# Fixed expert slots that load their rows after 24 of 32 tiles are scattered, with five shared units ahead of the slots and three behind

## What was changed

- Shared units ahead of the slots: 5 instead of 6; behind them: 3 instead of 2.
- For each expert VectorE compares the number of rows that the first 24 tiles give it with 256. A fixed slot's load waits for 48 scatters if there are at least 256, else for 64. A found slot's load waits for 64, as before.
- GpSimd waits, ahead of the scatter of tile 24, until the 48 scatters before it have landed.
- The first four slots' rows are loaded ahead of the found slots' weights; buffers for those weights: 4 instead of 5.
- In a unit, TensorE transposes the sums of the unit before ahead of its own down, and VectorE copies them ahead of the subtractions of `h_lo`.
- The load of `got2` waits for the last slot instead of the last unit, and chunk by chunk for the shared units that still read that storage.

```diff
-    WBUF = 5
+    WBUF = 4
-    BEFORE = SHARED - 2
+    AHEAD = 5
+    EARLY = 3
+    LATE_FROM = GROUPS[EARLY][0]
+    MOST = 16 * 2 * LATE_FROM
+    ALL = 16 * 2 * NT
...
                 at = e * TS if d is None else sp.value_load(slot_row[0:1, d:d + 1], min_val=0, max_val=XROWS - ROWS)
+                if d is None:
+                    landed = sp.value_load(need[0:1, e:e + 1], min_val=MOST, max_val=ALL)
+                    sp.wait_ge(scattered, landed)
+                else:
+                    sp.wait_ge(scattered, ALL)
...
+            sp.wait_ge(need_ready, 1)
+            sp.wait_ge(scattered, MOST)
+            for s in range(XBUF):
+                load_rows(s)
             sp.wait_ge(w_split, SPLITS)
             sp.wait_ge(slots_ready, 1)
             for d in range(OWN):
                 load_weights(d)
-            sp.wait_ge(scattered, 16 * 2 * NT)
-            for s in range(XBUF + 2):
+            for s in range(XBUF, XBUF + 2):
                 load_rows(s)
...
+                    if to is got2 and c >= AHEAD:
+                        sp.wait_ge(g_ready, FIRST_PIECE[unit_of_chunk(c) + 1])
...
-            sp.wait_ge(y_ready, UNITS)
+            sp.wait_ge(y_ready, unit_of(SLOTS))
...
+                if i == LATE_FROM:
+                    pool.wait_ge(scattered, MOST)
...
+            def needs():
+                dve.wait_ge(first_totals, 1)
+                then(dve.tensor_tensor(few[:, :], p_totals, more_than[:, 1, :, 0], ALU.is_lt))
+                dve.tensor_scalar(need[:, :], few[:, :], float(ALL - MOST), float(MOST), ALU.mult,
+                                  ALU.add).then_inc(need_ready, 1)
...
                 if t in RANK_STEP:
+                    if t == RANK_STEP[EARLY - 1]:
+                        pe.wait_ge(counted, EARLY)
+                        pe.matmul(p_totals, ones[:, :], carry[:, EARLY, :], start=True, stop=True).then_inc(first_totals, 1)
...
-                hidden(raised_in(n))
-                if n >= TURN_FROM and n != BEFORE - 1:
-                    add_sums(n - 1)
+                def sums():
+                    if n >= TURN_FROM:
+                        add_sums(n - 1)
+
+                hidden(raised_in(n), sums)
...
-                if n != BEFORE - 1:
-                    down(n)
-                    if n >= TURN_FROM:
-                        turn_sums(n - 1)
+                if n >= TURN_FROM:
+                    turn_sums(n - 1)
+                down(n)
```

More of the change, by code:

```diff
@@ L185, in gated_attention_and_experts @@
         slot_e = sb("slot_e", [P, DYN])
+        few = sb("few", [P, E])
+        need = sb("need", [P, E], I32)
         slot_late = sb("slot_late", [P, DYN])
@@ L206, in gated_attention_and_experts @@
         h_lo = sb("h_lo", [P, 2 * FH, CT], F32R)
-        x_spare = {low: (xT_lo if low else xT_hi)[:, XT:BEFORE, :].rearrange("p c t -> p (c t)") for low in (False, True)}
+        x_spare = {low: (xT_lo if low else xT_hi)[:, XT:AHEAD, :].rearrange("p c t -> p (c t)") for low in (False, True)}
         def by_tile(v):
@@ L298, in gated_attention_and_experts @@
         scattered = sem("scattered")
+        first_totals = sem("first_totals")
+        need_ready = sem("need_ready")
         wbuf_in = [sem(f"wbuf{i}_in") for i in range(WBUF)]
@@ L351, in up_bank, with unit_of, unit_of_chunk @@
             return 2 * (1 - q % 2) + which
+        def unit_of(s):
+            return AHEAD + s
         def slot_of(n):
-            return n - BEFORE if BEFORE <= n < BEFORE + SLOTS else None
+            return n - AHEAD if AHEAD <= n < AHEAD + SLOTS else None
         def chunk_of(n):
-            return n if n < BEFORE else n - SLOTS
+            return n if n < AHEAD else n - SLOTS
+        def unit_of_chunk(c):
+            return c if c < AHEAD else c + SLOTS
         def expert_of(s):
@@ L465, in turned_in @@
         def turned_in(n):
[L467 to L470, removed]
+            return [u for u in raised_in(n + 1) if slot_of(u) is not None] if n + 1 < UNITS else []
         def scatter_tiles(t):
@@ L542, in load_weights @@
                 if d >= WBUF:
-                    sp.wait_ge(y_ready, BEFORE + HIGHEST + d - WBUF + 1)
+                    sp.wait_ge(y_ready, unit_of(HIGHEST + d - WBUF) + 1)
                 elif d >= OWN:
-                    sp.wait_ge(g_ready, FIRST_PIECE[BEFORE])
+                    sp.wait_ge(g_ready, FIRST_PIECE[AHEAD])
                 for low, of in ((False, w_hi), (True, w_lo)):
                     sp.dma_start(wbuf(b, low).bitcast(F32), of[:, bass.ds(e, EW)].bitcast(F32)).then_inc(wbuf_in[b], 16)
+            sp.wait_ge(need_ready, 1)
+            sp.wait_ge(scattered, MOST)
+            for s in range(XBUF):
+                load_rows(s)
             sp.wait_ge(w_split, SPLITS)
@@ L878, in unit @@
                 turned, raised = turned_in(n), raised_in(n)
-                if n == BEFORE - 1:
-                    take_sums(n)
                 for slot in turned:
@@ L886, in unit @@
                     high(one)
-                if n != BEFORE - 1:
-                    take_sums(n)
+                take_sums(n)
             def scale_sums():
@@ L1114, in step @@
                     places(RANK_STEP.index(t))
+                if t == RANK_STEP[EARLY - 1]:
+                    needs()
                 if within(i):
@@ L1142, in step, with hidden @@
                     dve.tensor_scalar(var2_eps[:, m:m + 1], mv2[:, m, 1:2], EPS, None, ALU.add).then_inc(var2_done, 1)
-            def hidden(units):
+            def hidden(units, between):
                 raised = [q for n in units for q in pieces_of(n)]
@@ L1153, in hidden @@
                                       ALU.mult).then_inc(h_done, 1)
+                between()
                 for q in raised:
@@ L1228, in _ @@
                 first_aggregates([i, i + 1])
-            attention_steps(step, lambda: hidden([0]))
+            attention_steps(step, lambda: hidden([0], lambda: None))
             expert_units(unit)
@@ L1438, in unit @@
                     count_before(NG - 1)
-                if n == BEFORE - 1:
-                    down(n)
-                    turn_sums(n - 1)
                 turned, raised = turned_in(n), raised_in(n)
-                k = 2 if n == BEFORE - 1 else 1
-                for slot in turned[:k]:
+                for slot in turned[:1]:
                     turn_rows(slot)
@@ L1447, in unit @@
                     up(one)
-                for slot in turned[k:]:
+                for slot in turned[1:]:
                     turn_rows(slot)
```

## The computation

```
gates = sigmoid(xf @ Wg); vals, idx = top_k(gates, 2); vals = vals / vals.sum(-1)
w = zeros((T, E)).at[arange(T)[:, None], idx].add(vals)
shared = silu(xf @ Ws1) * (xf @ Ws3) @ Ws2
h = silu(einsum('td,edf->tef', xf, We1)) * einsum('td,edf->tef', xf, We3)
routed = einsum('tef,efd,te->td', h, We2, w)
x = x + tanh(g_ffn) * (shared + routed) / 3
```

## The kernel as it stood

| what | value |
|---|---|
| median of 3 runs | 418.51 us (418.02 to 419.2) |
| profiled execution: time, span | 417.88 us, 416.1 us |
| PE busy (TensorE matmul) | 336.0 us, 81% |
| DVE busy (VectorE) | 325.0 us, 78% |
| POOL busy (GpSimd) | 262.7 us, 63% |
| ACT busy (ScalarE) | 249.6 us, 60% |
| chain that ended last, by engine | PE 33%, POOL 26%, issue 14%, DVE 12%, ACT 10% |
| scatters into `expert_rows` (x64), POOL busy | 63.8 us |
| scatters into `token_sums` (x78), POOL busy | 77.4 us (39.5 and 37.9) |

### Profiler output for the unedited kernel

The page is one execution under the profiler, slowest core; times in us unless marked ns, Lnnn a source line. Parts: engine busy times, 40 slices in busy tenths (PEclk is TensorE's granted clock), DMA queues, the critical chain, the costliest instruction groups (busy, mean ns, idle before and its releaser), DMA issues.

```text
span 416.1 us, 10797 instructions
## 1 busy us (share of the span) xinstructions
PE 336.0 (81%) x3756; PEld 261.2 (63%) x3756; DVE 325.0 (78%) x862; ACT 249.6 (60%) x592; POOL 262.7 (63%) x372
## 2 busy tenths in 40 slices
PE   0599999999989998999865969399899999998300
PEld 0366666676657776777653757288788888996200
DVE  2478998999999999999982978257678887875367
ACT  1257888888847785677563436145566665664280
POOL 3385677767746898687758777204647777777600
PEclk9999999999969997899995969779999999999955
DMA  3979499961000000010101153354367766741397
GB/s 85 283 228 372 146 390 389 389 234 53 15 2 2 30 27 27 14 30 27 30 26 40 51 203 129 89 195 113 94 235 259 257 229 228 269 176 50 100 348 202
DMA packets 40468, 63.13 MB, mean 152 GB/s; under 512 B 5888, under 2 KB 25216, under 8 KB 40416
## 3 DMA queue, kind: packets, MB, share of 16 engines
q1 hardware_dynamic: 34288, 52.81, 36.8%
q0 software_dynamic: 4544, 9.38, 6.8%
q10 hardware_dynamic: 1584, 0.27, 0.4%
HBM read 17.39 MB, written 30.11 MB: 114 GB/s over the span
## 4 chain that ended last, share of the span: by engine, by line
PE 33%; POOL 26%; issue 14%; DVE 12%; ACT 10%; DMA 3%; POOLq 0%; DVEq 0%; SPq 0%; ACTq 0%
POOL token_sums L738 14%; POOL expert_rows L658 8%; PE ps L1315 5%; PE ps L1269 5%; PE ps L1304 3%; PE ps L1334 2%; ACT c_sb L897 2%; PE ps L1325 2%; DVE row_max L1088 2%; DVE x_sb L1222 2%; PE ps L1351 2%; PE ps L1374 2%; PE ps L1375 2%; PE ps L1376 2%; ACT w_hi L840 2%
## 5 line engine op out<-in xcount | busy, mean ns | idle before, releaser
L658 POOL DMA_INDIRECT expert_rows<-c_sb,pos x64 | 63.8, 996 | 17.0 <-issue 17.0
L738 POOL DMA_INDIRECT token_sums<-prob,y_at x40 | 39.5, 987 | 34.5 <-DVE prob L1192 23.3
L1152 DVE TENSOR_TENSOR prob<-ps,probT 128x512 f32<-128x512 f32 x55 | 37.6, 690 | 19.7 <-ACT probT L849 12.8
L849 ACT ACTIVATE probT<-ps 128x512 f32<-128x512 f32 x55 | 32.7, 599 | 32.6 <-PE ps L1376 24.7
L700 POOL TENSOR_TENSOR k_mask<-k_st,head_mask 128x512 f32<-128x512 f32 x32 | 33.5, 1045 | 27.1 <-ACT k_st L813 26.8
L1269 PE MATMUL ps<-k_mask,qT 32*64 32x256 f32 x512 | 45.6, 427 | 5.2 <-DVE prob L1094 4.5
L738 POOL DMA_INDIRECT token_sums<-probT,y_at x38 | 37.9, 998 | 17.5 <-issue 10.4
L1088 DVE TENSOR_REDUCE row_max<-ps 128x16 f32<-128x1024 f32 x32 | 39.1, 1221 | 12.6 <-PE ps L1269 12.3
L856 ACT ACTIVATE h_hi<-prob 128x512 fp32r<-128x512 f32 x55 | 34.5, 629 | 23.1 <-DVE prob L1152 23.1
L1158 DVE TENSOR_TENSOR h_lo<-prob,h_hi 128x512 fp32r<-128x512 f32 x55 | 37.7, 691 | 9.8 <-ACT h_hi L856 7.7
L821 ACT ACTIVATE probT<-ps 128x512 f32<-128x512 f32 x64 | 35.1, 595 | 9.1 <-PE ps L1315 8.9
(11 more groups left out here) (203 smaller groups left out, 971.1 us busy)
## 6 DMA issues: line engine op xcount, KB each, us to landing
expert_rows<-zeros SPq DMA_DIRECT2D x35, 520.0 KB, 5.6
wbuf_hi<-w_hi SPq DMA_DIRECT2D x12, 384.0 KB, 2.7
wbuf_lo<-w_lo SPq DMA_DIRECT2D x12, 384.0 KB, 3.1
c_sb<-expert_rows SPq DMA_DIRECT2D x12, 260.0 KB, 2.7
w_raw<-in_L_ffn_We_dram SPq DMA_DIRECT2D x24, 128.0 KB, 4.6
xT_hi<-w_hi SPq DMA_DIRECT2D x7, 384.0 KB
xT_lo<-w_lo SPq DMA_DIRECT2D x7, 384.0 KB
c_sb<-token_sums SPq DMA_DIRECT2D x8, 256.0 KB, 4.4
```

The costliest lines, as they stand in the source:

```text
L658: pool.indirect_dma_start(out=xs, out_offset=bass.IndirectOffsetOnAxis(pos[:, k, i:i + 1], 0), in_=c_sb[:, i, :], in_offset=None).then_inc ...
L738: pool.indirect_dma_start(out=ys, out_offset=bass.IndirectOffsetOnAxis(y_at[:, s, k:k + 1], 0), in_=yrows(s)[:, k * D:(k + 1) * D], in_off ...
L1152: dve.tensor_tensor(h[:, q % 2, :], ps[:, up_bank(q, 1), :], act_g[:, q % 2, :], ALU.mult).then_inc(h_done, 1)
```

## On the chip

The kernel now needs 3.6% less time.

| | before | after |
|---|---|---|
| median | 418.26 us (417.37 to 419.2, 4 runs) | 402.62 us (402.34 to 403.95, 4 runs) |
| ratio | 1 | 0.9635, 95% interval 0.9614 to 0.9655 |
| profiled execution: time, span | 417.88 us, 416.1 us | 403.95 us, 402.2 us |
| PE, DVE, POOL, ACT busy | 336.0, 325.0, 262.7, 249.6 us | 333.4, 323.7, 264.7, 249.6 us |
| first up matmul of slot 0 | 269.26 us | 256.52 us |

The kernel is 15.6 us faster by the medians, 13.9 us by the two profiled executions. The engines do the same work; the scaling starts 13.9 us earlier, and what lies behind it is as long as it was, so the whole gain of the profiled execution lies ahead of the scaling.

What follows compares the result with a forecast made beforehand. It took GpSimd's scatters to bound the kernel from the routing on; slot 0 some 13 us earlier moves the scaling from 394.79 to near 381 us, the 21 us behind stay: about 13 us less, 405 us, between 400 and 411 us.

Steps and rivals of the forecast that it cites:

- The start of slot 0, 13 us earlier: TensorE: rows there before it is through five shared units, near 256 us, so slot 0 starts some 13 us earlier.
- The clock, 2.5 us over the first slots: TensorE: without the standstill the clock stays up, giving about 2.5 us over the first slots.
- GpSimd's gapless run of scatters, from 309.9 to about 295 us: GpSimd: first gapless sum scatter moves from 309.90 to about 295 us, the last from 393 to about 378 us.
- the early turning of sums: Sums turned early: worth one or two us, at the first full slot only.
- That GpSimd bounds the kernel from the routing on: GpSimd: its scatters, one every 1.26 us over the tiles, bound the kernel from the routing on.
- GpSimd's new wait, 2 us, where it has slack: GpSimd: the new wait for landing, about 2 us, falls where it still has slack.
- TensorE's end, 12 us earlier, near 378 us: TensorE: ends near 378 us, 12 us earlier, after paying about 4.8 us for a third shared unit behind the slots.
- four weight buffers still leave three slots' time for each load: Found slots' weights: with four buffers each load still has three slots' time.
- The scaling at 381 us and 21 us behind it: End of kernel: scaling of the first half begins near 381 instead of 394.79 us; the 21 us behind it stay.
- The sum, 13 us: Whole kernel: all terms together make it about 13 us less, 405 us.
- an exchange of TensorE's work: TensorE: a third shared unit behind the slots costs about 4.8 us, and it gives up as much ahead.
- The way to the other side: Early fixed expert under 256 rows in 24 tiles: waits for all scatters, TensorE idles 7 us longer, about 424 us; slower 0.04.

Runs made afterwards that it cites:

- the rows late: Kernel after with every fixed slot's rows waiting for all 64 scatters again, the rest of the change left in: 424.88 us, ratio to before 1.0166.
- the two kernels with five weight buffers: Kernel after with a fifth buffer for found slots' weights: 402.28 us; the same with slots 4 and 5's rows loaded before the fourth weight load: 402.05 us.

## Afterwards

### Why the prediction came true, and what missed

**The main cause.** The early load of the fixed slots' rows makes the kernel faster. Taken out of the changed kernel, with everything else left in, it makes 424.9 us of 402.6 us; put into the old kernel alone it makes 409.0 us of 418.2 us, so it is 9.2 of the 15.6 us by itself. Before, the rows of slot 0 waited until the last of 64 scatters had landed, and TensorE had nothing to do from 261.3 to 267.2 us. Now they wait for 48, and slot 0's first up matmul comes at 256.5 us instead of 269.3 us.

**The start of slot 0, 13 us earlier: right.** It moved by 12.7 us. The rows were there before TensorE had done its five shared units.

**The clock, 2.5 us over the first slots: about right.** The granted clock was 0.50 from 266 to 272 us before, behind 5.9 us without a matmul, and is 1.00 there after. With the early load alone in the old kernel it is 1.00 there too, and slot 0's first up matmul and the gapless run of sum scatters are 37.7 us apart instead of 40.6 us: 2.9 us. In the changed kernel with only the early turning undone they are 38.9 us apart, which gives 1.7 us; that kernel differs from the old one in more than the clock.

**GpSimd's gapless run of scatters, from 309.9 to about 295 us: right in kind, 2.6 us too late.** It starts at 292.4 us. The mis-sized term is the early turning of sums, which was put at one or two us and measured 2.7 us on GpSimd: with it undone the run starts at 295.1 us. That GpSimd bounds the kernel from the routing on was not quite so even before: between its last tile and its first sums it stood 21.0 us, for work that waited for slot 0.

**GpSimd's new wait, 2 us, where it has slack: right.** It measured 2.14 us. The first sum scatter was ready when the tiles were through, and GpSimd still stood 1.4, 2.3 and 2.7 us before its gapless run began. The last scatter of the tiles, which the wait delays, held back the first found slot by 0.3 us. Why a wait stands there at all, no run here shows; the Trainium skill (DMA: Bandwidth & Descriptors, Why a DMA increments its semaphore by 16 and not by 1) says that with two DMAs in flight on one semaphore a count can be reached before the first of them has landed in full.

**TensorE's end, 12 us earlier, near 378 us: too early by 2 to 4 us.** ScalarE's copy of the last down's sums came at 380.4 instead of 388.3 us, 7.9 us earlier, and TensorE's very last matmuls began at 381.1 instead of 389.6 us, 8.6 us earlier. The prediction's own terms don't give 12 us: 13 us for slot 0 and 2.5 us for the clock, less 4.8 us for the third shared unit behind the slots, are 10.7 us. The step that failed beside that is "four weight buffers still leave three slots' time for each load". A buffer comes free with the down of the slot four back, and the next up that needs it stands one unit ahead of its own, so there are two slots in between, and of 256-row slots those are 5.8 us less what lies around them. TensorE stood 3.36 us there in four waits, where the old kernel with five buffers had none. But mending it gained nothing that the times resolve: with a fifth buffer and the row loads kept ahead of it the waits for weights fell to 1.30 us, and the kernel took 402.05 us, which can't be told from 402.62 us.

**The scaling at 381 us and 21 us behind it: the numbers right, 380.9 and 21.3 us, the first in part by luck.** The scaling waits for the later of two ends: TensorE's last sums, and the first load of sums, which waits for GpSimd. The forecast had both ends near 378 us and a load behind GpSimd's. Measured, the first load, which doesn't wait for the last slot's two scatters, was issued at 374.1 us and the last scatter began at 374.8 us, both earlier than forecast, and the scaling followed TensorE, which was later than forecast. One error in each direction met in the right number.

**The sum, 13 us; measured 15.6 us by the medians, 13.9 us by the profiled executions.** What is left between 13.9 and 15.6 us is that the profiled execution of the changed kernel was the longest of its four (403.95 us).

**What the remaining 6.4 us came from.** With the early rows alone the kernel takes 409.0 us, and ScalarE stands 6.4 us at the end for a load of sums that waits for GpSimd, while TensorE is through. The rest of the change removes this wait; which part of it does so was not shown one by one. With the early rows and five units ahead, but sums turned late, it took 403.3 us; with the early turning and six ahead, 403.4 us; with both, 402.6 us. So either of the two can be undone at little cost, but all three kernels also share four weight buffers, the plain order of the last unit ahead and the later load of the second half, none of which was tried alone. Had the two parts added up, undoing one would have cost more; it doesn't, since TensorE's end then comes last, or nearly. The prediction took the split as an exchange of TensorE's work, and no run contradicts that.

**The way to the other side (rows that wait for all scatters, 424 us).** It didn't come about here, since each expert of the first seven slots had its 256 rows after 24 tiles. Its time was right: forced, it measured 424.9 us. The forecast had TensorE idle 7 us longer in front of the slots; it stood 20.4 us in one piece, 14.5 us longer than before, while slot 0 began 7.5 us later. The difference is work of shared units that stands behind slot 0's transposes in TensorE's order and waited with them. With other inputs it could come about.

### What to carry to other kernels

- When a consumer waits for the whole of a slow stream (here 64 scatters 1.26 us apart) but needs only some of it, count what it needs and let it start at a safe part: 16 scatters less to wait for were worth 9 us alone. Pay attention to the order behind it: with a static order that puts such a consumer ahead of ready work, late data cost more than the old wait did here (424.9 against 418.2 us).
- Where two engines end nearly together, judge each part of a change by the end that it moves. Parts that shorten the same end beyond the other don't add up: the second of two was worth 0.7 us here, less than the runs differ among themselves.
- A buffer of a ring is free for fewer units than the ring has buffers, as the next use stands ahead of its own unit; and a load added to fill a new buffer can push back one that is needed sooner (1.72 us here).

### What the hardware showed

- An indirect scatter of 128 rows occupied GpSimd for 0.96 us and from the start of one to the start of the next it mostly took 1.26 us, through more than 60 in a row. In the kernels before and after a scatter of sums landed 2.2 to 4.6 us after its issue, so the bar in the timeline ends long before the data are there; the Trainium skill (Perfetto Trace Analysis, DMA Instruction — SWDGE (GPSIMD)) says that the profiler's end is that of the descriptors and not of the transfer, and the trace agrees (0.96 us of bar, 2.33 us to landing of the 48th scatter).
- After 20 us without a matmul, from 249 to 270 us with the rows late, TensorE started at a granted clock of 0.50 (1.2 GHz) and came back to 1.00 (2.4 GHz) at work: 0.50 from 269 to 272 us, 0.74 on average from 272 to 275 us, 1.00 from 275 to 278 us. After 5.9 us without one, in the kernel before, it started at 0.50 too.
- A part that the experiments don't touch moves between the profiled executions: the scatter of tile 24 begins at 246.6 us in the kernel after, at 246.0 us with the rows late, and at 243.7 and 243.8 us in the two kernels with five weight buffers. In these two the zeros lie elsewhere, but their profiled executions were also among the shortest of theirs (399.7 and 400.3 us against medians of 402.3 and 402.1 us), so whether it is the program or the execution isn't shown. Times of single profiled executions are therefore compared from a common event, such as slot 0's first up matmul.
